# Loading a multi-hot matrix in whole batch groups instead of half groups

## The edit

The stream lies in HBM by group instead of by slab: a partition's 80 chunks of a group are one row of 40 KB. Groups 0 to 13 come in one transfer each, into two neighbouring slots of the ring, once both are free. Group 14 comes in two transfers of a slab each, and group 15 in pieces as before. There is one landing semaphore for each pair of slots, and TensorE waits for it once a group. For the last two groups SyncE relays the landings of the pieces to the semaphores on which TensorE's loop waits.

```diff
--- before.py
+++ after.py
@@ -129,16 +129,19 @@
         HOT_BANKS = 4
         hot_banks = [b[0:HOTS, :, :].rearrange("p a e -> p (a e)") for b in product_banks[2:]]
 
-        landed = [sem(f"x_landed_{r}") for r in range(RING)]
-
-        next_landed = [sem("x_half_landed"), landed[RING - 2]]
-        last_landed = [sem(f"x_part_landed_{i}") for i in range(len(LAST_PARTS) - 1)] + [landed[RING - 1]]
-
-
-        begin = [sem(f"slot_may_begin_{i}") for i in range(2)]
+        landed = [sem(f"x_landed_{r}") for r in range(RING // SLABS)]
+
+
+        slab_landed = [sem("x_slab_landed"), landed[-2]]
+        next_landed = [sem(f"x_half_landed_{i}") for i in range(2)]
+        last_landed = [sem(f"x_part_landed_{i}") for i in range(len(LAST_PARTS) - 1)] + [landed[-1]]
+
+
+        begin = [sem(f"block_may_begin_{i}") for i in range(2)]
         ROUNDS = TOTAL // RING
         ROUND_BLOCKS = RING // SLABS
-        parts_in = {i: sem(f"part_in_{i}") for i in range(1, len(LAST_PARTS) - 1)}
+        half_in = sem("half_in")
+        parts_in = {i: sem(f"part_in_{i}") for i in range(len(LAST_PARTS) - 1)}
         PART_AHEAD, DG_AHEAD, ACT_AHEAD = ROUNDS, 4, 2
         w_landed = [sem(f"w_landed_{i}") for i in range(2)]
         tail_landed, small_landed = sem("tail_landed"), sem("small_landed")
@@ -181,15 +184,17 @@
 
             rows = out.rearrange("(p b) e -> p b e", b=NB)
             for i in range(ROUNDS - 1):
-                for slot in range(2):
-                    sp.wait_ge(landed[RING - 2 + slot], 16 * i + 16)
-                    sp.sem_inc(begin[slot], 1)
+                for b in range(2):
+                    sp.wait_ge(landed[b - 2], 16 * i + 16)
+                    sp.sem_inc(begin[b], 1)
+            sp.wait_ge(slab_landed[0], 16)
+            sp.sem_inc(begin[0], 1)
             sp.wait_ge(next_landed[0], 16)
-            sp.sem_inc(begin[0], 1)
+            sp.sem_inc(begin[1], 1)
+            sp.wait_ge(next_landed[1], 16)
+            sp.sem_inc(half_in, 1)
             for i, (lo, hi) in enumerate(((0, NB - 1), (NB - 1, NB))):
                 if i == 1:
-                    sp.wait_ge(last_landed[0], 16)
-                    sp.sem_inc(begin[1], 1)
                     for part in parts_in:
                         sp.wait_ge(last_landed[part], 16)
                         sp.sem_inc(parts_in[part], 1)
...
@@ -217,31 +220,38 @@
 
         @block.gpsimd
         def _(pool):
-            def load(n):
-                nc.gpsimd.dma_start(ring[:, n % RING, :], x_stream[n]).then_inc(landed[n % RING], 16)
+
+            def load(q):
+                at = SLABS * q % RING
+                nc.gpsimd.dma_start(ring[:, at:at + SLABS, :].rearrange("p s n -> p (s n)"), x_stream[q]
+                                    ).then_inc(landed[at // SLABS], 16)
 
             load(0)
             nc.gpsimd.dma_start(tail_bf[:, :].rearrange("o (c n) -> o c n", n=P), x_dirtail.rearrange("o (c n) -> o c n", n=P)
                                 ).then_inc(tail_landed, 16)
             nc.gpsimd.iota(steps[:, :], [[1, P]], base=0, channel_multiplier=-1).then_inc(rate_step, 1)
-            for n in range(1, RING):
-                load(n)
+            for q in range(1, RING // SLABS):
+                load(q)
 
             def wait_free(n):
                 q, s = divmod(n - RING, SLABS)
                 pool.wait_ge(act_mm if s == SLABS - 1 else used, q + 1)
                 pool.wait_ge(checked, n - RING + 1)
 
-            for n in range(RING, TOTAL - 2):
+            for q in range(RING // SLABS, NB - 2):
+                wait_free(SLABS * q + SLABS - 1)
+                load(q)
+            for s in range(SLABS):
+                n = SLABS * (NB - 2) + s
                 wait_free(n)
-                load(n)
+                nc.gpsimd.dma_start(ring[:, n % RING, :], x_stream[NB - 2, :, s * SLAB * P:(s + 1) * SLAB * P]).then_inc(slab_landed[s], 16)
             wait_free(TOTAL - 2)
             for h in range(2):
                 nc.gpsimd.dma_start(ring[:, RING - 2, h * HALF * P:(h + 1) * HALF * P],
-                                    x_stream[TOTAL - 2, :, h * HALF * P:(h + 1) * HALF * P]).then_inc(next_landed[h], 16)
+                                    x_stream[NB - 1, :, h * HALF * P:(h + 1) * HALF * P]).then_inc(next_landed[h], 16)
             wait_free(TOTAL - 1)
             for i, (lo, hi) in enumerate(LAST_PARTS):
-                nc.gpsimd.dma_start(ring[:, RING - 1, lo * P:hi * P], x_stream[TOTAL - 1, :, lo * P:hi * P]
+                nc.gpsimd.dma_start(ring[:, RING - 1, lo * P:hi * P], x_stream[NB - 1, :, (SLAB + lo) * P:(SLAB + hi) * P]
                                     ).then_inc(last_landed[i], 16)
 
         @block.scalar
@@ -381,7 +391,10 @@
                                                ALU.mult, ALU.add).then_inc(act_merged, 1)
 
             def check(n):
-                dve.wait_ge(landed[n % RING], 16 * (n // RING) + 16)
+                if n == SLABS * (NB - 2):
+                    dve.wait_ge(slab_landed[0], 16)
+                else:
+                    dve.wait_ge(landed[n % RING // SLABS], 16 * (n // RING) + 16)
                 if n:
                     dve.wait_ge(checked, n)
                 else:
@@ -401,7 +414,7 @@
             nc.vector.tensor_tensor(seen[:, 0:half_words], seen[:, 0:half_words], seen[:, half_words:], ALU.bitwise_or).then_inc(folded, 1)
             dve.wait_ge(folded, 1)
             for h in range(2):
-                dve.wait_ge(next_landed[h], 16 * ROUNDS if h else 16)
+                dve.wait_ge(next_landed[h], 16)
                 if h:
                     dve.wait_ge(checked, TOTAL - 1)
                 nc.vector.tensor_tensor(seen[:, 0:half_words], seen[:, 0:half_words],
@@ -467,6 +480,7 @@
             pe.sem_inc(wide_used, 1)
             pe.sem_inc(dg_merged, DG_AHEAD)
             pe.sem_inc(act_merged, ACT_AHEAD)
+            pe.sem_inc(half_in, PART_AHEAD)
             for part in parts_in.values():
                 pe.sem_inc(part, PART_AHEAD)
 
@@ -523,14 +537,16 @@
                         for j in range(SLAB):
                             c = s * SLAB + j
                             entries = ring[:, slot, j * P:(j + 1) * P]
-                            if j == 0 and slot >= RING - 2:
-                                pe.wait_ge(begin[slot - (RING - 2)], i + 1)
-                            if slot < RING - 2 and j == 0 or slot == RING - 2 and j == HALF or slot == RING - 1 and j == LAST_PARTS[-1][0]:
-                                pe.wait_ge(landed[slot], 16 * i + 16)
-                            if slot == RING - 1:
+                            if c == 0 and b >= ROUND_BLOCKS - 2:
+                                pe.wait_ge(begin[b - (ROUND_BLOCKS - 2)], i + 1)
+                            elif c == 0 or b == ROUND_BLOCKS - 2 and c == SLAB or b == ROUND_BLOCKS - 1 and c == SLAB + LAST_PARTS[-1][0]:
+                                pe.wait_ge(landed[b], 16 * i + 16)
+                            if b == ROUND_BLOCKS - 1:
+
+                                if c == HALF:
+                                    pe.wait_ge(half_in, i + 2)
                                 for part in parts_in:
-                                    if LAST_PARTS[part][0] == j:
-
+                                    if SLAB + LAST_PARTS[part][0] == c:
                                         pe.wait_ge(parts_in[part], i + 2)
                             if b == 0 and (c == 0 or (c + W_STREAM) % GROUP == 0):
                                 pe.wait_ge(lo_done, (c + W_STREAM) // GROUP + 1)
@@ -590,8 +606,8 @@
     x[full_d + DIR_AT:full_d + DIR_AT + MIXED_DIR] = a["r_director_idx"][:, full_d:full_d + MIXED_DIR].T
     x[full_d + GENRE_AT:full_d + GENRE_AT + GENRES] = a["r_genre_idx"].T
     x[full_d + P:] = a["r_actors_idx"][:, 0:full_a].T
-    x = columns(x).reshape(SLABS, SLAB, P, NB, P).transpose(3, 0, 2, 1, 4)
-    stream = np.ascontiguousarray(x).reshape(TOTAL, P, SLAB * P)
+    x = columns(x).reshape(CHUNKS, P, NB, P).transpose(2, 1, 0, 3)
+    stream = np.ascontiguousarray(x).reshape(NB, P, CHUNKS * P)
     w = np.zeros((WSLOTS, E, P), a["L0_rec_W_actor"].dtype)
     w[W_GENRE, :, GENRE_AT:GENRE_AT + GENRES] = a["L0_rec_W_genre"]
     w[W_DIRTAIL, :, DIR_AT:DIR_AT + MIXED_DIR] = a["L0_rec_W_director"][:, full_d:full_d + MIXED_DIR]
```

More of the change, by code:

```diff
@@ L206, in _ @@
                     sp.dma_start(wide_tail_raw, x_dirtail[:, bass.ds(q * P, P)]).then_inc(wide_tail_landed, 16)
[L207 to L212, removed]
+                    with sp.Fori(0, CHUNKS) as c:
+                        sp.wait_ge(wide_used, q * CHUNKS + c + 1)
+                        sp.dma_start(wide_raw, x_stream[bass.ds(q, 1), :, bass.ds(c * P, P)].rearrange("s p n -> (s p) n")
+                                     ).then_inc(wide_landed, 16)
                     sp.wait_ge(wide_merged, past(3 * q + 3))
```

## What the kernel has to compute

```python
def _multihot_emb(idx_int, W):
    x = idx_int.astype(jnp.float32)
    emb = jnp.einsum('bv,ev->be', x, W)
    return emb / jnp.sum(x, axis=1, keepdims=True)
rate_emb = emb_rate[rate_idx]
genre_emb = _multihot_emb(genre_idx, W_genre)
director_emb = _multihot_emb(director_idx, W_director)
actors_emb = _multihot_emb(actors_idx, W_actor)
feats = jnp.concatenate((rate_emb, genre_emb, director_emb, actors_emb), axis=1)
return jnp.einsum('bf,ef->be', feats, W_lin) + b_lin
```

## The kernel as it stood

| | before |
|---|---|
| time, median of 3 (lowest, highest) | 212.16 us (212.09, 212.37) |
| the profiled execution: time, span | 212.36 us, 210.6 us |
| granted TensorE clock, mean | 0.923 |
| busy: TensorE matmul, VectorE | 157.0 us (75%), 139.4 us (66%) |
| busy: ScalarE, GpSimd | 20.4 us (10%), 20.6 us (10%) |
| chain that ended last, share of `ring<-x_stream` | 63% |
| HBM read, over the span | 86.76 MB, 414 GB/s |

### One profiled run, no edit

The page is one execution under the profiler, slowest core; times in us unless marked ns, Lnnn a source line. Parts: engine busy times, 40 slices in busy tenths (PEclk is TensorE's granted clock), DMA queues, the critical chain, the costliest instruction groups (busy, mean ns, idle before and its releaser), DMA issues.

```text
span 210.6 us, 3540 instructions
## 1 busy us (share of the span) xinstructions
PE 157.0 (75%) x1484; PEld 139.2 (66%) x1484; DVE 139.4 (66%) x198; ACT 20.4 (10%) x38; POOL 20.6 (10%) x43
## 2 busy tenths in 40 slices
PE   0799985999996686777585669865585977685974
PEld 0489975999995575666485558755475866575852
DVE  1612899999998737585573748567373856747994
ACT  2152783000000000000000000000000000000043
POOL 7200000121111111100111110101124000000000
PEclk9996697899999889999789996999889699799998
DMA  7999999999999999999999999999999999999991
GB/s 192 301 324 215 216 216 218 217 212 216 215 216 217 218 214 216 216 214 218 216 216 218 218 214 216 216 212 216 218 216 218 217 216 214 216 212 211 210 246 23
DMA packets 6087, 45.43 MB, mean 216 GB/s; under 512 B 832, under 2 KB 1216, under 8 KB 2112
## 3 DMA queue, kind: packets, MB, share of 16 engines
q0 software_dynamic: 5360, 41.95, 95.1%
q1 hardware_dynamic: 720, 3.39, 4.2%
HBM read 86.76 MB, written 0.52 MB: 414 GB/s over the span
## 4 chain that ended last, share of the span: by engine, by line
DMA 63%; PE 4%; DVE 2%; POOL 1%; issue 1%; ACT 0%; ACTq 0%; SPq 0%; DVEq 0%; POOLq 0%
DMA ring<-x_stream 63%; PE acts L475 3%; DVE seen L389 1%; POOL ring L244 1%; ACT junk L281 0%; DVE sums_dg L354 0%; DVE seen L432 0%; DVE out_sb L366 0%; DVE sums_act L354 0%; PE products L552 0%; DVE inv_dg L353 0%; DVE wide L435 0%; ACTq L66 0%; DVE out_sb L380 0%; SPq L186 0%
## 5 line engine op out<-in xcount | busy, mean ns | idle before, releaser
L389 DVE TENSOR_TENSOR seen<-seen,ring 128x2560 uint32<-128x2560 uint32 x30 | 84.7, 2824 | 47.8 <-DMA ring<-x_stream 47.3
L475 PE MATMUL acts<-w_parts,ring 128*128 128x193 bf16 x1008 | 98.1, 257 | 19.2 <-DMA ring<-x_stream 16.1
L475 PEld LDWEIGHTS acts<-w_parts,ring 128*128 128x128 bf16 x1008 | 91.0, 102 | 24.0 <-DMA ring<-x_stream 18.7
L475 PE MATMUL dirgen<-w_parts,ring 128*128 128x193 bf16 (+1 forms) x304 | 36.1, 268 | 25.4 <-DMA ring<-x_stream 17.3
L475 PEld LDWEIGHTS dirgen<-w_parts,ring 128*128 128x128 bf16 (+1 forms) x304 | 27.9, 104 | 33.1 <-DMA ring<-x_stream 18.8
L221 POOL DMA_DIRECT2D ring<-x_stream x30 | 16.0, 545 | 132.1 <-PE acts L475 83.4
L281 ACT ACTIVATE junk<-ring,minus_one 128x1536 bf16<-128x1536 uint16 (+1 forms) x2 | 2.3, 1148 | 168.4 <-DMA ring<-x_stream 168.4
L354 DVE TENSOR_REDUCE sums_dg<-dirgen 128x128 f32<-128x384 f32 x16 | 8.6, 538 | 0.0
L332 DVE TENSOR_TENSOR w_parts<-w_rest,w_parts 128x512 bf16<-128x512 f32 (+1 forms) x11 | 7.0, 646 | 0.1
L264 ACT CAST w_parts<-w_rest 128x512 bf16<-128x512 f32 (+1 forms) x11 | 6.5, 592 | 2.1 <-DVE w_rest L341 2.1
L341 DVE TENSOR_TENSOR w_rest<-products,w_parts 128x512 f32<-128x512 f32 x4 | 2.7, 690 | 5.6 <-ACT w_parts L268 5.4
(11 more groups left out here) (57 smaller groups left out, 68.0 us busy)
## 6 DMA issues: line engine op xcount, KB each, us to landing
ring<-x_stream POOLq DMA_DIRECT2D x30, 1280.0 KB, 42.9
w<-w_pairs SPq DMA_DIRECT2D x1, 2048.0 KB, 14.6
ring<-x_stream POOLq DMA_DIRECT2D x2, 640.0 KB, 41.1
ring<-x_stream POOLq DMA_DIRECT2D x2, 384.0 KB, 41.1
w<-w_pairs SPq DMA_DIRECT2D x1, 576.0 KB, 3.9
out<-out_sb SPq DMA_DIRECT2D x1, 480.0 KB, 5.9
ring<-x_stream POOLq DMA_DIRECT2D x1, 256.0 KB, 43.2
ring<-x_stream POOLq DMA_DIRECT2D x2, 128.0 KB, 44.0
```

The source lines that it names most:

```text
L389: nc.vector.tensor_tensor(seen[:, :], seen[:, :], ring[:, n % RING, :].bitcast(U32), ALU.bitwise_or).then_inc(checked, 1)
L475: return nc.tensor.matmul(region[:, t, 0:MOVING], entries, w_parts[rows, slot, 0:MOVING], start=start, stop=False, skip_group_check=True)
```

## Measured

About level: a run takes 0.27% less time than it did.

The changed kernel took 211.45 us (median of 8, 211.27 to 211.88) against 212.09 us before (median of 8, 211.94 to 212.37): a ratio of 0.9973, with a 95% interval of 0.9964 to 0.9981. That is 0.57 us less, between 0.40 and 0.76.

A forecast was written before the change was run, and what follows sets the result against it. The int32 stream was taken to bound the kernel, its DMA engines always busy; 126 packets fewer on each engine at about 7 ns save 0.9 us, giving 211.3 us, range 209.8 to 212.6.

The forecast's parts named there:

- faster as the likeliest case: The whole kernel's time: the changed kernel is faster than before, chance 0.50, against 0.15 for slower.
- the forecast's second case: The whole kernel's time: the changed kernel stays within 0.2% of the kernel before, chance 0.35.
- The stream bounds the kernel: Int32 stream: DMA engines always busy at 216 GB/s written in the steady stretch; about 1.7 us of checking follows its end.
- The packets that go: Stream's queue: 14 transfers and 1792 of 5360 packets fewer, so 112 row packets and 14 small ones fewer per engine.
- The price, about 7 ns for every one of them, 0.9 us in all: Each DMA engine: 126 packets fewer at 0 to 22 ns save 0 to 2.8 us; taken as about 7 ns, 0.9 us.
- The upper bound of 22 ns a packet: Half-slab stretch of the stream: 210 GB/s against 216, at most some 22 ns per added packet of about 760 ns.
- Coarse blocks don't starve the stream: Ring: a block needs about 7.4 us on TensorE, its checks 5.65 us, within 12.1 us of transfer; three further blocks queued.
- the forecast way to 214 us: Near 60 us: late weights and whole-block ring release leave the queue dry for a moment, adding about 2 us.
- The weights come later, at no cost: Weight loads, sharing engines with rows twice as long, may come some us later; TensorE has idle time after 60 us.

## Afterwards

### Why the prediction was right, and which terms were off

The prediction was 211.3 us, in a range of 209.8 to 212.6, and faster as the likeliest case; the kernel took 211.45 us, 0.27% less than before (0.19 to 0.36%, so the forecast's second case, within 0.2%, is only just missed). The main cause: the stream from HBM sets the end, its DMA engines work without a pause, and beside the bytes each row packet costs an engine 3.4 ns and each transfer about 20 ns. Groups as one transfer with rows of 40 KB took 12.100 us each instead of 12.149 us. Of these 49 ns the longer rows are 27 and the single transfer is 22: with whole-group transfers but rows of 20 KB a group took 12.127 us. Over 14 groups that is 0.69 us, against a measured 0.57 us (0.40 to 0.76).

- **The stream bounds the kernel.** Right. The tail after the last landing stayed the same, and the last landing moved from 206.69 us (in a trace of the kernel before that took 212.00 us) to 206.10 us (the changed kernel at 211.41 us).
- **The packets that go.** Right: 112 row packets fewer on each engine, and 14 small ones, one for each transfer. The queue had 5360 packets before and 3344 after, which is 16 x 126 fewer.
- **The price, about 7 ns for every one of them, 0.9 us in all.** The sum came near by luck: one common price stood for two, too high for the rows and too low for the transfers. A row packet costs 3.4 ns: with rows of 10 KB a group took 12.205 us, 56 ns more for 16 packets more on an engine. A transfer costs about 20 ns: with four transfers for a group instead of two it took 12.188 us, 39 ns more. So 112 x 3.4 + 14 x 22 ns = 0.38 + 0.31 us, where the forecast at 7 ns each was 0.78 + 0.10 us. Whether those 20 ns are the small packet itself or something else where two transfers meet wasn't separated; the trace records each of these 4-byte packets at 22 ns, which fits. Nor was it separated what in a row takes the 3.4 ns, as every row came as one packet in all runs.
- **The times beside the rates.** The runs' times bear out the row packets best: with rows of 10 KB the kernel took 213.24 us, and 15 groups x 56 ns are 0.84 of the 1.11 us that is more (0.81 to 1.38). For the transfers the rates are clear and the times are not: whole groups with the old rows took 212.03 us, where 0.3 us less was due, and twice the transfers took 213.27 us, where 212.7 us was due. Both scatter by more than a microsecond, and the cause is open. Their fastest runs lie where the rates put them: 211.80 us, 0.24 us below the fastest run of the kernel before taken beside it (0.31 due for 14 transfers fewer), and 212.66 us, 0.70 us above (0.64 due for 32 transfers more).
- **The upper bound of 22 ns a packet.** Both prices stayed under it, but the reading behind it failed. It set 210 GB/s between 195 and 200 us, as the rate of half rows, against 216 in the steady stretch, and took the 207 GB/s between 190 and 195 us for a rate of whole rows. Those windows count a packet whole where it starts: with packets at an edge in proportion the kernel before ran at 214.7 GB/s from 190 to 195 us and at 213.3 from 195 to 200 us, so most of the drop was counting. Nor do they hold what they were taken for: in the kernel before 64% of the bytes that started in the first window came in half rows, and 38% of those in the second in rows shorter still. With half rows all along the stream moved 20.619 MB in 96 us, 214.8 GB/s against 215.8 with whole rows.
- **Coarse blocks don't starve the stream.** Right, and so the forecast way to 214 us, a queue that runs dry near 60 us, didn't happen: from 48 to 72 us the DMA share was 1.01. TensorE's part was sized by its full clock, 7.4 us a group; in the changed kernel a group took it 7.3 to 9.6 us, the longest with a granted clock of 0.67 in 83.49 to 92 us, still less than the 12.1 us between groups. GpSimd's timeline after (start us, us, what, idle before it and what ended it) shows the first reload of the ring, for group 4:

```profile
46.84 0.53 POOL L226 DMA_DIRECT2D ring<-x_stream  x1 [42.53 <-DVE seen L402]
54.45 0.53 POOL L226 DMA_DIRECT2D ring<-x_stream  x1 [7.08 <-DVE seen L402]
```

  It is issued 24.5 us before group 4 has landed. By then 3.08 of the four groups ahead of it had been moved, so the queue still held most of a group, about 11 us of transfer.
- **The weights come later, at no cost.** Right in both. The issues by line of the changed kernel (KB each, us to landing) show it:

```profile
w<-w_pairs SPq DMA_DIRECT2D x1, 2048.0 KB, 21.3
```

  Before:

```profile
w<-w_pairs SPq DMA_DIRECT2D x1, 2048.0 KB, 14.6
```

  TensorE waited 4.5 us for them and still caught up: it then waited 3.4 us for the landing of group 4. The longer the stream's rows, the later the weights land: 12.5 us with rows of 10 KB, 14.3 to 16.4 us with rows of 20 KB (two traces of the kernel before, slabs in two transfers each, whole groups in the old rows, and the changed kernel with its first four groups back in slabs), 21.3 us with rows of 40 KB. The Trainium skill, DMA: Bandwidth & Descriptors, in "Queues, rings and completion order", says that an engine takes turns between its queues packet by packet; the later landing beside longer rows agrees.

The Trainium skill, DMA: Bandwidth & Descriptors, "Anatomy of one DMA — SWDGE (gpsimd) path", gives a fixed cost of about 2.0 us for a DMA, most of it waiting for the write's receipt, and calls the bubble of the semaphore write tiny, about one cycle. In this stream, which never ran dry, the first isn't paid for each transfer: 14 transfers fewer were worth 0.31 us by the rates, not 14 x 2.0 = 28 us, and from 84 to 180 us the engines' recorded time stayed above 100% across the ends of the transfers. On the second this trace differs, as far as the 20 ns for each transfer are that write.

### What to carry to other kernels

When a stream keeps the DMA engines busy from end to end, what is left to win there is the price of packets and transfers: 3.4 ns for a row packet and 20 ns for a transfer, on each engine, against the 759 ns that a row of 20 KB in HBM (10 KB written) took of the stream (12.149 us / 16). Count what goes on one engine, multiply, and expect tenths of a per cent. To see such a term, compare bytes moved over a long stretch, or two landings many groups apart; in two traces of the kernel before the last landings lay 0.36 us apart, from the start alone, where the whole gain is 0.57 us.

### What the runs showed that was not expected

The rate of the stream repeats far better than the time: 12.149 and 12.149 us a group in two executions of one kernel whose times differ by 0.36 us, and 12.100 us in both kernels with rows of 40 KB. In the profile's DMA view from 84 to 180 us the stream's packets took more than the engines' time, and less so with longer rows; before and after:

```profile
q0 software_dynamic: 2274, 20.72, 102.4%
```

```profile
q0 software_dynamic: 1150, 20.69, 100.7%
```

The second share is too low, since this view too counts a packet whole where it starts; with packets at an edge in proportion the shares are 102.4% and 101.2%. So the share of recorded time fell by 1.2%, and the time of a group by 0.4%. The packets' own times say why: one of 10 KB written was recorded at 775 ns on average and one of 20 KB written at 1528 ns, so that two short ones take 22 ns more than a long one, but a group lost only 3.4 ns for each packet more. Most of a row packet's own cost is hidden behind its neighbour. The 4-byte packet of a transfer, recorded at 22 ns, has about the price of a whole transfer, so if it is all of that price, nothing of it is hidden.
